# Two conditioned linear-attention layers: Q first in the head, q times attention in 32-row tiles, another order of work

## The edit

Q of the first sequence is computed before K of the pair, by halves (`q_first`, `q_first_lower`, `q_first_row`); K follows by halves too. The stream brings the Q weights before the K weights. Scaling and splitting of x in the head go by single sequences. `attn` loses its blocks and holds 33 columns for a head; `q_times_attn` is 16 products a sequence with 32 rows each, four heads into four banks. The lists of all engines have another order behind the head.

```diff
-PIECES = ([("w", 0, m, h) for m in (KW, QW, VW) for h in range(2)]
+PIECES = ([("w", 0, m, h) for m in (QW, KW, VW) for h in range(2)]
-ON_VECTOR = [PLACE["w", 0, m, h] for m in (KW, QW) for h in range(2)] + [...]
+ON_VECTOR = [PLACE["w", 0, QW, 0], PLACE["w", 0, QW, 1], PLACE["w", 0, KW, 0]] + [...]
-WARM_START, WARM_TURNED = 18, 10
+WARM_START, WARM_TURNED = 18, 6
-            attn = sb("attn", [P, 2, C, HC, V1], c=c)
+            attn = sb("attn", [P, 2, C, V1], c=c)
+            def q_first(h):
+                out = bank_b[:, 0]
+                pe.wait_ge((xhi_first_a, xhi_first)[h], 1)
+                for c in (2 * h, 2 * h + 1):
+                    pe.wait_ge((cast_a, cast_p)[c % 2], h + 1)
+                    nc.tensor.matmul(out, x_hi(c, 0), w_hi[:, QW, c, :], start=(c == 0), stop=False)
+                pe.wait_ge(xlo_first, h + 1)
+                for c in (2 * h, 2 * h + 1):
+                    nc.tensor.matmul(out, x_lo(c, 0), w_hi[:, QW, c, :], start=False, stop=False)
...
-            def q_times_attn(p, s):
...
-                for c in range(C):
-                    last = nc.tensor.matmul(bank[:, c // 2, (c % 2) * HC * V1:(c % 2 + 1) * HC * V1],
-                                            q_expT[:, s, c, :], attn[:, s, c].rearrange("p h d -> p (h d)"),
-                                            start=True, stop=True)
+            def q_times_attn(p):
...
+                for s in range(2):
+                    for c in range(C):
+                        for j in range(HC):
+                            part = slice(j * DH, (j + 1) * DH)
+                            last = nc.tensor.matmul(bank_ty[:, j, y_cols(s, c)], q_expT[part, s, c, :], attn[part, s, c, :], start=True, stop=True)
+                last.then_inc(y_done, 2)
             def turn_y(u, s):
                 pe.wait_ge(y_normed, 2 * u + s + 1)
+                if layer(u) == 0 and s == 0:
+                    pe.wait_ge(y_read, 2 * u + 2)
...
             turn_x(0, 0)
-            turn_x(0, 1)
-            keep_warm(WARM_TURNED)
-            k0_first()
-            q0(0, 0)
+            keep_warm(WARM_TURNED)
+            q_first(0)
+            turn_x(0, 1)
+            q_first(1)
+            q_first_lower(0)
+            k_first(0)
+            k_first(1)
+            k_first_lower()
+            q_first_lower(1)
+            for f in range(C):
+                k_first_end(f)
+            q_first_row()
             q0(0, 1)
...
-            def attn_blocks(p, s):
+            def attn_copy(p, s):
...
-                for j in range(HC):
-                    part = slice(DH * j, DH * j + DH)
-                    last = nc.vector.tensor_copy(attn[part, s, :, j, 0:DH],
-                                                 bank_y[part, s].rearrange("p (c h e) -> p c h e", c=C, h=HC)[:, :, j, :])
-                last.then_inc(attn_done, 1)
+                nc.vector.tensor_copy(attn[:, s, :, 0:DH], bank_y[:, s, 0:P].rearrange("p (c e) -> p c e", c=C)).then_inc(attn_done, 1)
```

More of the change, by code:

```diff
@@ L61 @@
 PLACE = {piece: i for i, piece in enumerate(PIECES)}
-ON_VECTOR = [PLACE["w", 0, m, h] for m in (KW, QW) for h in range(2)] + [PLACE["w", 1, QW, 0], PLACE["w", 1, VW, 0], PLACE["w", 1, VW, 1]]
-UPPERS = [i for i, x in enumerate(PIECES) if x[0] == "w" and i > 0]
+ON_VECTOR = [PLACE["w", 0, QW, 0], PLACE["w", 0, QW, 1], PLACE["w", 0, KW, 0]] + [PLACE["w", 1, QW, 0], PLACE["w", 1, VW, 0], PLACE["w", 1, VW, 1]]
+UPPERS = [i for i, x in enumerate(PIECES) if x[0] == "w" and i > 1]
 ON_POOL = [i for i, x in enumerate(PIECES) if x[0] == "w" and i not in ON_VECTOR]
-WARM_START, WARM_TURNED = 18, 10
+WARM_START, WARM_TURNED = 18, 6
 def layer(u):
@@ L220, in x_bank, with first_cols, y_cols, y_parts @@
             return (bank_t, bank_b, bank_b, bank_y)[u]
-        def y_bank(s):
-            return (bank_y, bank_t)[s][:, :, 0:2 * HC * V1].rearrange("p b (h d) -> p b h d", d=V1)
+        def first_cols(s, c):
+            return (bank_t, bank_a)[s][:, c // 2, (c % 2) * T:(c % 2 + 1) * T]
+        def y_cols(s, c):
+            return slice((s * C + c) * V1, (s * C + c + 1) * V1)
+        def y_parts(s):
+            return bank_ty[:, :, s * C * V1:(s + 1) * C * V1].rearrange("p j (c d) -> p c j d", c=C)
         def z_bank(u, s, c):
@@ L284, in build @@
         x_in = [sem(f"x_in{p}") for p in range(PAIRS)]
-        x_second_in, first_upper = sem("x_second_in"), sem("first_upper")
+        x_second_in = sem("x_second_in")
+        (cast_a, cast_p, x_first_turned, x_first_a, x_first_v, xhi_first_a, xhi_first, xlo_first) = [
+            sem(n) for n in "cast_a cast_p x_first_turned x_first_a x_first_v xhi_first_a xhi_first xlo_first".split()]
         attn_done_a = sem("attn_done_a")
@@ L490, in _ @@
             root(0, 1)
+            first_cast(1)
+            first_cast(3)
+            lower(0, KW, 1)
+            root(1, 0)
             lower(0, VW, 0)
             lower(0, VW, 1)
-            root(1, 0)
+            root(1, 1)
             k_scale(0, 0)
             k_scale(0, 1)
-            root(1, 1)
             bias_res(0)
+            lower(0, OW, 0)
             y_root(0, 0)
-            lower(0, OW, 0)
             y_root(0, 1)
             lower(0, OW, 1)
+            bias_res(1)
             lower(1, KW, 0)
+            lower(1, KW, 1)
             k_scale(1, 0)
             k_scale(1, 1)
-            bias_res(1)
             root(2, 0)
             root(2, 1)
-            lower(1, KW, 1)
             lower(1, QW, 1)
@@ L514, in _ @@
             root(3, 1)
+            v_mask(0, 0)
+            lower(1, OW, 0)
+            y_root(2, 0)
+            v_mask(0, 1)
+            v_mask(1, 0)
+            lower(1, OW, 1)
             bias_res(2)
-            v_mask(0, 0)
+            y_root(2, 1)
+            v_mask(1, 1)
             bias_res(3)
[L518 to L524, removed]
             y_root(3, 0)
@@ L545, in x_scale, with first_cast, x_scale_first, x_upper_first @@
                                          scale=col(base + NS, c), bias=col(base + NB, c)).then_inc(x_scaled_a, 1)
+            def first_cast(c):
+                loaded(act, c // 2)
+                nc.scalar.copy(w_hi[:, QW, c], raw[:, c // 2, (c % 2) * D:(c % 2 + 1) * D]).then_inc(cast_a, 1)
+            def x_scale_first(s):
+                act.wait_ge((x_first_turned, x_turned)[s], 1)
+                for c in range(C // 2):
+                    nc.scalar.activation(x_cols[:, c, s], first_cols(s, c), ACT.Identity,
+                                         scale=col(NS, c), bias=col(NB, c)).then_inc((x_first_a, x_scaled_a)[s], 1)
+            def x_upper_first():
+                act.wait_ge(x_first_a, 2)
+                nc.scalar.copy(xT_hi[:, 0:C // 2, 0], x_cols[:, 0:C // 2, 0]).then_inc(xhi_first_a, 1)
             def x_norm(u, s):
@@ L586, in last_attn_blocks @@
                 act.wait_ge(attn_done, 2)
-                for j in range(HC):
-                    part = slice(DH * j, DH * j + DH)
-                    last = nc.scalar.copy(attn[part, 1, :, j, 0:DH],
-                                          bank_y[part, 1].rearrange("p (c h e) -> p c h e", c=C, h=HC)[:, :, j, :])
-                last.then_inc(attn_done_a, 1)
+                nc.scalar.copy(attn[:, 1, :, 0:DH], bank_y[:, 1, 0:P].rearrange("p (c e) -> p c e", c=C)).then_inc(attn_done_a, 1)
             def q_read(p):
@@ L678, in _ @@
             act.wait_ge(cols_in, 16)
[L679 to L682, removed]
+            first_cast(0)
+            x_scale_first(0)
+            rows_upper(1)
+            x_upper_first()
+            first_cast(2)
+            x_scale_first(1)
+            upper(0, KW, 0)
+            rows_upper(0)
             upper(0, KW, 1)
-            rows_upper(1)
@@ L723, in _ @@
-            upper(1, VW, 0)
[L724 to L728, removed]
+            x_scale(2)
+            last_attn()
+            x_upper(2)
+            act.wait_ge(v_read, 2 * PAIRS)
+            act.wait_ge(res_biased, 2 * PAIRS)
+            wide_load(1)
+            upper(1, VW, 0)
+            upper(1, VW, 1)
             y_norm(1, 0)
-            upper(1, VW, 1)
             y_norm(1, 1)
@@ L805, in turn_x @@
                 for c in range(C):
[L806 to L809, removed]
+                    out = first_cols(s, c) if u == 0 else x_bank(u)[:, c // 2, (c % 2) * PT + s * T:(c % 2) * PT + (s + 1) * T]
+                    last = nc.tensor.transpose(out, x_rows[:, c, s], ident[:])
+                    if c % 2 and (s == 1 or u == 0):
+                        last.then_inc(x_turned if s == 1 else x_first_turned, 1)
             def x_read(u):
@@ new lines, in q_first_lower, with q_first_row, k_first_term @@
+            def q_first_lower(h):
+                lower_ready(pe, PLACE["w", 0, QW, h])
+                for c in (2 * h, 2 * h + 1):
+                    nc.tensor.matmul(bank_b[:, 0], x_hi(c, 0), w_lo[:, QW, c, :], start=False, stop=False)
+            def q_first_row():
```

(90 more changed lines are left out.)

253 lines of the change are left out of this document (99 added, 154 removed).

## The program it belongs to

```python
# layer 0 (x: 32 x 128 x 512, 16 heads of 32)
xn = layernorm(x)
q, k, v = xn @ Wq + bq, xn @ Wk + bk, xn @ Wv + bv
k = where(mask, -inf, k); v = where(mask, 0, v)
q = softmax(q, axis=-1)                    # over the 32 features of a head
k = softmax(k, axis=2)                     # over the positions of a sequence
attn = einsum('bhse,bhsd->bhed', k, v)     # 32 x 32 for each head
y = einsum('bhtd,bhed->bhte', q, attn)
h = layernorm(y) * (1 + scale) + shift     # scale, shift = silu(emb) @ film_emb_W + b
x = x + silu(h) @ film_out_W + film_out_b
# layer 1: the same frame, with softmax(q k^T) v as its attention
```

## Where the time went without the edit

| what | before |
|---|---|
| time, median of 3 | 169.76 us |
| the profiled execution | 170.62 us |
| its span on the slowest core (core 7) | 169.1 us |
| spans of the 8 cores | 164.9 to 169.1 us |
| granted clock of core 7, of the others | 0.979, 1.000 |
| TensorE busy | 153.7 us (91%) |
| VectorE busy | 118.2 us (70%) |
| ScalarE busy | 75.3 us (45%) |
| GpSimd busy | 71.8 us (42%) |
| TensorE on the chain that ended last | 59% |
| moved by DMA | 20.30 MB |

### One profiled run, no edit

The page is one execution under the profiler, slowest core; times in us unless marked ns, Lnnn a source line. Parts: engine busy times, 40 slices in busy tenths (PEclk is TensorE's granted clock), DMA queues, the critical chain, the costliest instruction groups (busy, mean ns, idle before and its releaser), DMA issues.

```text
span 169.1 us, 4518 instructions; the slowest of 8 cores (164.9 to 169.1 us)
## 1 busy us (share of the span) xinstructions
PE 153.7 (91%) x1558; PEld 129.8 (77%) x1558; DVE 118.2 (70%) x274; ACT 75.3 (45%) x127; POOL 71.8 (42%) x105
## 2 busy tenths in 40 slices
PE   5759999998999969969999899999999989995993
PEld 5759988854998848868993777788997868674783
DVE  5269998978887999878616798375041997466782
ACT  3029621157084674490454500866543027562550
POOL 6320596900259928691589001690628210202100
PEclk9987999999999999999999999999999999998799
DMA  4799999729983430018331800000000000100023
GB/s 116 180 314 283 347 250 325 294 45 355 300 330 127 137 111 4 0 36 340 124 124 42 336 0 4 0 6 0 4 0 0 0 6 6 62 4 0 0 68 124
DMA packets 6390, 20.30 MB, mean 120 GB/s; under 512 B 976, under 2 KB 1232, under 8 KB 6368
## 3 DMA queue, kind: packets, MB, share of 16 engines
q1 hardware_dynamic: 5790, 18.91, 33.7%
q10 hardware_dynamic: 578, 1.10, 2.1%
HBM read 18.96 MB, written 1.05 MB: 118 GB/s over the span
## 4 chain that ended last, share of the span: by engine, by line
PE 59%; DVE 15%; issue 9%; POOL 6%; DMA 4%; ACT 4%; DVEq 1%; SPq 0%; POOLq 0%; ACTq 0%
PE bank_a L867 6%; PE bank_b L1023 5%; PE bank_t L825 5%; DMA res<-x 4%; PE bank_b L867 3%; PE bank_y L1023 2%; PE bank_a L796 2%; PE bank_b L1028 2%; PE bank_t L830 2%; PE bank_a L825 2%; PE bank_a L1122 2%; PE bank_a L888 2%; PE bank_t L888 2%; DVE y_stats L1489 2%; DVE shift_q L1425 2%
## 5 line engine op out<-in xcount | busy, mean ns | idle before, releaser
L441 POOL TENSOR_TENSOR w_lo<-raw,w_hi 128x512 fp32r<-128x512 f32 x18 | 24.9, 1410 | 19.1 <-ACT w_hi L537 19.1
L412 POOL TENSOR_TENSOR y_rstd<-y_moments,eps 128x1 f32<-128x1 f32 x8 | 2.7, 334 | 35.4 <-DVE y_moments L1494 35.4
L537 ACT CAST w_hi<-raw 128x1024 fp32r<-128x1024 f32 x15 | 15.4, 1045 | 2.8 <-PE bank_b L852 1.2
L556 ACT ACTIVATE yz<-yz,y_shift,y_rstd 128x512 f32<-128x512 f32 x6 | 4.9, 815 | 18.8 <-POOL y_shift L419 18.8
L867 PE MATMUL bank_a<-xT_hi,w_hi 128*128 128x256 f32 x48 | 12.3, 290 | 0.0
L867 PE MATMUL bank_a<-xT_hi,w_lo 128*128 128x256 f32 x48 | 12.0, 283 | 0.0
L796 PE MATMUL bank_a<-ident 128*128 128x128 f32 x56 | 9.6, 351 | 1.9 <-POOL ident L473 1.9
L796 PEld LDWEIGHTS bank_a<-ident 128*128 128x128 f32 x56 | 9.4, 267 | 1.9 <-issue 1.9
L427 POOL TENSOR_TENSOR res<-res,wide_rows 128x512 f32<-128x512 f32 x8 | 10.7, 1364 | 0.0
L622 ACT ACTIVATE z_tanh<-yz 128x512 f32<-128x512 f32 (+1 forms) x10 | 5.2, 543 | 12.1 <-DVE yz L1508 12.1
L1508 DVE TENSOR_SCALAR yz<-bank_y,film 128x128 f32<-128x128 f32 x22 | 7.5, 403 | 3.9 <-PE bank_y L1009 3.9
(11 more groups left out here) (264 smaller groups left out, 485.7 us busy)
## 6 DMA issues: line engine op xcount, KB each, us to landing
raw<-stream SPq DMA_DIRECT2D x32, 512.0 KB, 8.5
wide_rows<-wide ACTq DMA_DIRECT2D x2, 512.0 KB, 8.0
out<-res SPq DMA_DIRECT2D x3, 256.0 KB, 2.1
res<-x SPq DMA_DIRECT2D x2, 256.0 KB, 4.8
res<-x SPq DMA_DIRECT2D x1, 512.0 KB, 11.6
out<-res SPq DMA_DIRECT2D x2, 128.0 KB, 1.9
key_less<-key_row SPq DMA_DIRECT2D x3, 8.0 KB
cols_sb<-cols ACTq DMA_DIRECT2D x1, 46.0 KB, 3.2
```

The lines of the kernel that those rows point to most:

```text
L441: nc.gpsimd.tensor_tensor(out=w_lo[:, m, 2 * h + j], in0=raw[:, slot_of(i), j * D:(j + 1) * D], in1=w_hi[:, m, 2 * h + j].bitcast(F32), op ...
L537: nc.scalar.copy(w_hi[:, m, 2 * h:2 * h + 2].rearrange("p c d -> p (c d)"), raw[:, slot_of(i)]).then_inc(w_upper, 1)
```

## Timing with the edit

Slower: a run takes 3.8% more time than it did.

| what | before | changed |
|---|---|---|
| time, median (4 runs of each, same chip) | 169.88 us | 176.74 us |
| lowest and highest | 169.45, 170.14 us | 175.36, 178.23 us |
| ratio, with its 95% interval | | 1.0379 (1.0284 to 1.0474) |
| the profiled execution | 170.62 us | 175.78 us |
| spans of the 8 cores | 164.9 to 169.1 us | 169.5 to 174.2 us |

The account below looks back on a forecast made before the run. TensorE was taken as the limit where the change acts. Head, q times attention and attn copies, less the give-back, summed as 169.8 - 1.7 - 2.1 - 0.8 + 1.6 = 166.8 us, 8 times in 10 between 164.2 and 169.6.

Parts of the forecast that it names:

- At about 1.0 us a pair the change saves 2.1 us: q times attention: 4.1 us for two pairs now; small products priced from v times k save 2.1 us.
- I count 1.7 us won: Head: Q of the first sequence, about 2.8 us, fits two thirds where filler ran; 1.7 us won after later K.
- worth perhaps 0.8 us: Copies into attn: TensorE waits 1.3 and 0.6 us for them; one copy for four saves perhaps 0.8 us.
- I give back 1.6 us: Allowance of 1.6 us for sequences together, turn_y waiting for both, GpSimd's head load, VectorE and ScalarE chains, new order.
- strongest way to the other side: Head: gaps between first Q products keep the clock low into K, GpSimd's lower part of K comes late; 171.0 us.

## Review

### Why the prediction was wrong

The change makes the kernel 3.8% slower (176.74 against 169.88 us), where 166.8 us was forecast with a chance of 0.16 for slower.

**The main cause of the outcome is TensorE's clock.** In the profiled execution of the changed kernel every core has one to five stretches (falls) at the lower of the two levels of the granted clock, 0.50 (1.2 GHz), each costing about 1.7 us; before, seven cores had none and the eighth two. Averaged over the cores, that is 4.2 us lost against 0.4, while the work at full clock is the same (151.1 and 151.4 us) and idle time is up by 1.4 us, mainly in the head. The kernel takes what its slowest core takes, and that core lost 8.5 us. A run shows that this is a cause: with products of the identity put in front of five waits of TensorE and no useful work moved, the mean loss went from 4.2 to 1.05 us, the mean span from 171.1 to 168.8 us, and the ratio to the kernel before from 1.038 to 1.018 (1.008 to 1.029). The sum of the forecast had no term for this.

**"At about 1.0 us a pair the change saves 2.1 us" (q times attention): mis-sized, and the step that failed first.** The small products take 1.99 us a pair where the large ones took 2.04, so they save next to nothing of the 2.1 us. The forecast took its price from v times k, products of like count but with 32 columns of weights. The new ones have 128 columns of weights for 33 moving ones. The weight loads (mean ns of one behind the busy time) told them apart before the change; from the groups of the kernel before, core 3, the scores (one of their two groups of 64, which run side by side) and v times k:

```profile
L1122 PEld LDWEIGHTS bank_a<-kT,qT 32*128 32x128 f32 x64 | 4.2, 186 | 0.1
...
L986 PEld LDWEIGHTS bank_y<-kx,v 128*32 128x32 f32 x128 | 1.3, 112 | 0.3 <-issue 0.3
```

The scores have the shape of the new weights: 186 ns for a load, and 128 records in 4.2 us, 33 ns a record. In the changed kernel a small product's weight load takes 187 ns and a record 31 ns; 64 x 31 ns is 1.98 us. The Trainium skill, page "TensorE: Matmul & The Clock Gate", section "Wait — 56ns, not 53.3ns?", says "Start-to-start never drops below ≈25 ns however small N is", which the trace agrees with for these products, at 31 and 33 ns; the records of v times k, with 32 columns of weights, are closer together (61 in 0.71 us, 12 ns each), so the measurement goes ahead of the sentence there.

**What came in place of the saving.** The small form also changed what TensorE does around it. It made both sequences wait for each other: put alone into the kernel before, it took 175.94 us (ratio 1.0365), with two new waits of 3.7 us in all for y on the core read, idle time up by 2.8 us and 3.1 us lost to the clock on the mean. Behind the second pair's products the clock fell on seven of eight cores where none fell before, at nearly the same total of waits around them (1.72 and 1.69 us). And near 43 us of the changed kernel the 32 small products (64 records) stopped on five of eight cores for 0.46 to 2.10 us with no semaphore behind it; the three cores without a stop kept the full clock there. But neither the form nor a stop is needed for a fall: with the large products put back into the changed kernel no product run stopped, and the clock still fell near 77 us on seven of eight cores.

**"I count 1.7 us won" by computing Q of the first sequence ahead of K in the head: wrong in sign.** It read the head of the one core whose second sequence came late, where filler ran from 11.77 to 15.75 us; that is a fixed count of 20 records, which took 3.98 us there, where the clock had fallen, and 2.40 us on core 3. On the other seven cores K began at 11.2 to 12.2 us, so about 2 us of filler was there to be replaced, not 4, and little of it before x was ready: on core 3 Q began at 11.17 us, after a wait of 0.95 us for ScalarE's cast, and on five cores it began within 0.4 us of where K had begun. Then V waited 0.77 us for GpSimd, to which one lower part had been moved. The head ended up some 2.1 us behind on core 3. With the old head in the new order three cores came down to 167.5 to 168.3 us, but others had stops of up to 4.84 us in the small products, and the kernel took 179.94 us.

**One copy into `attn` in place of four, "worth perhaps 0.8 us": right in direction, mis-sized.** The two waits for it went from 1.3 and 0.6 to 0.8 and 0.95 us, 0.2 us in sum. With the old form in the new order they are 2.5 and 1.8 us, so one copy in place of four does save time there, 2.6 us. The kernel with the old form took 177.07 us, the same as the changed one: its mean span is 2.3 us longer, but its slowest core lost less to the clock, and the slowest core sets the time.

**"I give back 1.6 us" for both sequences together and the new order: too little.** Both together, with the small products alone in the old order, already cost 2.8 us of idle time on the mean and 2.7 us more lost to the clock. The rest of the order has no price of its own: with head, attention and scores all put back the kernel took 182.46 us, but there TensorE had new waits for other engines (2.6 and 2.1 us). What the order does show is at the end of layer 1: the scores no longer run ahead of two transposes, waits of 1.11 and up to 1.22 us now stand close together between 136 and 145 us on every core, and the clock fell behind them on six of eight.

**The forecast's strongest way to the other side was the right mechanism in too small a place.** It had the clock stay low behind gaps in the head and named 171.0 us. Most of the falls came in the middle and at the end; only the slowest core had one in the head.

**Left open.** Why the short products stop without a semaphore: the DMA queue of kind "instruction" (q8, 0.02 MB a transfer) has a transfer between 41.0 and 42.5 us on all five cores that stop, whose products start at 41.2 to 42.7 us, and between 38.0 and 40.0 us, ahead of the products, on the three that do not. The DMA moved 259 to 281 GB/s from 36 to 54 us on these cores. So late supply of instructions fits; no run tried it. The Trainium skill, page "Runtime: NRT & Kernel Launch", section "Instruction fetch mechanics", has instructions come in 16 KiB blocks by DMA, at a cost "mostly hidden"; the size agrees with the trace's 0.02 MB, and no run here shows whether such a fetch was the stop. Why the same waits let the clock fall on six cores and not on two is open too. What share each part has in the falls is open as well, since parts taken back one at a time made new waits. The remaining 1.8% with the waits filled is not explained in full; the slowest core of its profile lost 5.0 us, with a late head and a stop of 1.38 us.

### What to carry to other kernels

Before a change is judged, split TensorE's span on every core into idle time, time lost to the clock (busy time x (1 - granted clock)) and work: here only the second moved much, and a busy share that rises can be a slower clock. Price small row-tile products by rows with the same weight shape, not by their count, and a head by all cores, not by the slowest one. Where a new order bares two waits close together, as by moving the work ahead of them behind, filler in front of them is a cheap test, and its gain shows what the clock had cost.

### What the runs showed of the hardware that was not expected

- Nearly the same total of waits (1.7 us) around the same busy time of products (about 2.0 us) let the clock fall on seven of eight cores with 32 products of 32 rows, and on none with 8 of 128 rows; the waits lay otherwise, and in another order the clock fell on seven cores with the 8 large products too. Two waits of 1.1 and 1.2 us with 0.85 us of products between them were followed by 0.63 us for a product that takes 0.39.
- A fall costs about 1.7 us wherever it comes, and the same waits do not bring it on every core: behind two waits at the end of layer 1 the clock fell on six of eight cores, while two cores with waits as long kept 1.00. The slowest of eight then carries up to five falls.
- A run of short records, 31 ns each, can stop for 0.46 to 4.84 us with no semaphore to be seen, and a kernel's neighbouring parts move that: 2.10 us at most in the changed kernel, 4.84 us with the old head. In the changed kernel the five cores that stopped had an instruction transfer at 41.0 to 42.5 us, the three that did not at 38.0 to 40.0.
